# Graph edge stage: the edge weights of a step computed one step sooner, with three message buffers and eight record buffers

### What is the reference?

```python
h = silu(edge_length_embedded @ W_mlp1 / sqrt(10))      # edges x 100
ew = h @ W_mlp2 / sqrt(100)                             # edges x 256
wa, wb, wc, wd = ew[:, :64], ew[:, 64:128], ew[:, 128:192], ew[:, 192:]
g0, g1 = f0[edge_src], f1[edge_src]                     # gathered rows
y0, y1 = edge_attr[:, 0], edge_attr[:, 1:4]
m0a = wa * g0 * y0[:, None]
m0b = wb * einsum('eum,em->eu', g1, y1) / sqrt(3)
m1a = wc[:, :, None] * g0[:, :, None] * y1[:, None, :]
m1b = wd[:, :, None] * g1 * y0[:, None, None]
s_mid = segment_sum(concat([m0a, m0b], 1), edge_dst)
v_mid = segment_sum(concat([m1a, m1b], 1), edge_dst)
```

### What was edited?

TensorE's turn becomes: weights of step n+1, hidden layer of n+2, sums of n-1. ScalarE's turn becomes: silu of n+2, scalings of n, weighted one-hot of n+1. VectorE flushes the sums of step n-3 where it flushed those of n-2. Messages have three buffers. Records have eight, and their load for step n waits for the hidden layer of n-4 and for messages and scalings of n-8, where it waited for messages and scalings of n-4. The second message-sized room comes from other tiles: `dot` and one `hot` now lie in weight tiles that are no longer needed. The instructions of a step stay the same.

```diff
-        self.n, self.k, self.pieces, self.len = n, n % 4, pieces, GC // pieces
+        self.n, self.k, self.e, self.pieces, self.len = n, n % 4, n % 8, pieces, GC // pieces
...
-        el, edge = four("el", [P, GE], f32r), four("edge", [P, GC, REC], i32)
+        el, edge = four("el", [P, GE], f32r), [m.sb(f"edge{k}", [P, GC, REC], i32) for k in range(8)]
...
-        msg = [left[:, k * GC * MSG:(k + 1) * GC * MSG].rearrange("p (c n) -> p c n", c=GC) for k in range(2)]
+        msg = [left[:, k * GC * MSG:(k + 1) * GC * MSG].rearrange("p (c n) -> p c n", c=GC) for k in range(3)]
...
+        dot = [w[:, :].rearrange("p (c n) -> p c n", c=GC) for w in (K.w_nodeA, K.w_nodeB)]
+        hot = [left[:, k * GC * P:(k + 1) * GC * P].rearrange("p (c n) -> p c n", c=GC) for k in range(3)]
+        hot.append(K.w_qT[:, :, :].rearrange("p z n -> p (z n)").rearrange("p (c n) -> p c n", c=GC))
...
-                sp.wait_ge(c["messages"], n + 1)
-                sp.wait_ge(c["scaled"], n + 1)
+                if n >= 4:
+                    sp.wait_ge(c["hidden"], n - 3)
+                if n >= 8:
+                    sp.wait_ge(c["messages"], n - 3)
+                    sp.wait_ge(c["scaled"], n - 3)
...
             silu(0, 0)
+            silu(1, 1)
             weighted(STEPS[0])
-            for st in STEPS[1:]:
-                silu(st.n, st.k)
-                scalings(st.n - 1, (st.k - 1) % 4)
-                weighted(st)
-            scalings(NI - 1, (NI - 1) % 4)
+            for n in range(NI):
+                if n + 2 < NI:
+                    silu(n + 2, (n + 2) % 4)
+                scalings(n)
+                if n + 1 < NI:
+                    weighted(STEPS[n + 1])
...
-                if n >= 2 and STEPS[n - 2].pieces > 2:
-                    flushes += homes(STEPS[n - 2], STEPS[n - 2].early, STEPS[n - 2].pieces)
-                elif n >= 2:
-                    flushes += homes(STEPS[n - 2], 0, STEPS[n - 2].pieces)
-                if n >= 1 and STEPS[n - 1].pieces > 2:
+                if n >= 3 and STEPS[n - 3].pieces > 2:
+                    flushes += homes(STEPS[n - 3], STEPS[n - 3].early, STEPS[n - 3].pieces)
+                elif n >= 3:
+                    flushes += homes(STEPS[n - 3], 0, STEPS[n - 3].pieces)
+                if n >= 2 and STEPS[n - 2].pieces > 2:
                     now = max(len(flushes), 1)
-                    flushes += homes(STEPS[n - 1], 0, STEPS[n - 1].early)
+                    flushes += homes(STEPS[n - 2], 0, STEPS[n - 2].early)
...
             hidden(STEPS[0])
             weights(0, 0)
             hidden(STEPS[1])
-            for st in STEPS[1:]:
-                weights(st.n, st.k)
-                if st.n >= 2 and STEPS[st.n - 2].early < STEPS[st.n - 2].pieces:
-                    sums(STEPS[st.n - 2], STEPS[st.n - 2].early, STEPS[st.n - 2].pieces)
-                if st.n + 1 < NI:
-                    hidden(STEPS[st.n + 1])
-                sums(STEPS[st.n - 1], 0, STEPS[st.n - 1].early)
-            sums(STEPS[NI - 1], 0, STEPS[NI - 1].pieces)
+            weights(1, 1)
+            hidden(STEPS[2])
+            for n in range(1, NI + 1):
+                if n + 1 < NI:
+                    weights(n + 1, (n + 1) % 4)
+                if n >= 2 and STEPS[n - 2].early < STEPS[n - 2].pieces:
+                    sums(STEPS[n - 2], STEPS[n - 2].early, STEPS[n - 2].pieces)
+                if n + 2 < NI:
+                    hidden(STEPS[n + 2])
+                sums(STEPS[n - 1], 0, STEPS[n - 1].early)
```

More of the change, by code:

```diff
@@ L780 @@
 STEPS = step_list()
+if any(st.pieces > 2 for st in STEPS[-3:]):
+    raise ValueError("the last steps are flushed whole")
 def load_values(nc, engine, table, first, count, top):
@@ L808, in edges @@
         left = room[:, 4 * GC * D:]
-        msg = [left[:, k * GC * MSG:(k + 1) * GC * MSG].rearrange("p (c n) -> p c n", c=GC) for k in range(2)]
[L810 to L813, removed]
+        msg = [left[:, k * GC * MSG:(k + 1) * GC * MSG].rearrange("p (c n) -> p c n", c=GC) for k in range(3)]
+        left = left[:, 3 * GC * MSG:]
+        dot = [w[:, :].rearrange("p (c n) -> p c n", c=GC) for w in (K.w_nodeA, K.w_nodeB)]
+        hot = [left[:, k * GC * P:(k + 1) * GC * P].rearrange("p (c n) -> p c n", c=GC) for k in range(3)]
+        hot.append(K.w_qT[:, :, :].rearrange("p z n -> p (z n)").rearrange("p (c n) -> p c n", c=GC))
         ps_e = [m.ps(f"edge{k}", 2) for k in range(2)]
@@ L834, in _ @@
                     at = slice(j * st.len, (j + 1) * st.len)
-                    sp.dma_start(edge[k][:, at, :].rearrange("p c n -> p (c n)"),
+                    sp.dma_start(edge[st.e][:, at, :].rearrange("p c n -> p (c n)"),
                                  A["edge"][bass.ds(t, 1), :, 0:st.len * REC].rearrange("a p n -> (a p) n")).then_inc(here, 16)
@@ L849, in _ @@
                         out=rows[k][:, j, :], out_offset=None, in_=K.table_d.rearrange("t p d -> (t p) d"),
-                        in_offset=bass.IndirectOffsetOnAxis(ap=edge[k][:, j, 0:1], axis=0)).then_inc(gathered[k], 16)
+                        in_offset=bass.IndirectOffsetOnAxis(ap=edge[st.e][:, j, 0:1], axis=0)).then_inc(gathered[k], 16)
             nc.clear_and_free_semaphores(K.settled)
@@ L859, in silu, with scalings @@
                                      scale=1 / math.sqrt(BAS)).then_inc(c["act"], 1)
-            def scalings(n, k):
+            def scalings(n):
                 act.wait_ge(c["outer"], n + 1)
-                g = msg[k % 2]
+                g = msg[n % 3]
                 for j in range(GC):
@@ L866, in scalings @@
                         x = nc.scalar.activation(g[:, j, D + MUL * (i + 1):D + MUL * (i + 2)], g[:, j, 2 * D:MSG],
-                                                 ACT.Identity, scale=y[k][:, j, 1 + i:2 + i])
+                                                 ACT.Identity, scale=y[n % 8][:, j, 1 + i:2 + i])
                 x.then_inc(c["scaled"], 1)
@@ L876, in weighted @@
                         act.wait_ge(c["hot"], st.order + (j // st.len + 1))
-                    x = nc.scalar.activation(hot_y[k % 2][:, j, :], hot[k][:, j, :], ACT.Identity, scale=y[k][:, j, 0:1])
+                    x = nc.scalar.activation(hot_y[k % 2][:, j, :], hot[k][:, j, :], ACT.Identity, scale=y[st.e][:, j, 0:1])
                 x.then_inc(c["hot_y"], 1)
@@ L916, in one_hot @@
                                        K.item_base[:, st.at + j:st.at + j + 1],
-                                       edge[k][:, at, 1:2].to_broadcast([P, st.len, P]),
+                                       edge[st.e][:, at, 1:2].to_broadcast([P, st.len, P]),
                                        ALU.add, ALU.is_equal).then_inc(c["hot"], 1)
@@ L924, in by_attributes @@
                 v.tensor_tensor(dot3[:, :, :, :], rows[k][:, :, MUL:D].rearrange("p c (i u) -> p c i u", i=3),
-                                y[k][:, :, 1:4].unsqueeze(3).to_broadcast([P, GC, 3, MUL]),
+                                y[n % 8][:, :, 1:4].unsqueeze(3).to_broadcast([P, GC, 3, MUL]),
                                 ALU.mult).then_inc(c["dot3"], 1)
@@ L936, in products @@
             def products(n, k):
-                f, g = rows[k], msg[k % 2]
+                f, g = rows[k], msg[n % 3]
                 w = ps_e[k % 2][:, :].rearrange("p (c b u) -> p c b u", c=GC, b=4)
@@ L970, in _ @@
             products(NI - 1, (NI - 1) % 4)
-            for st in STEPS[NI - 2:]:
+            for st in STEPS[NI - 3:]:
                 for f in homes(st, 0, st.pieces):
@@ L1002, in sums @@
                         for o, rows_hot in ((0, hot_y[k % 2]), (1, hot[k])):
-                            x = t.matmul(into[:, o * D:(o + 1) * D], rows_hot[:, j, :], msg[k % 2][:, j, o * D:(o + 1) * D],
+                            x = t.matmul(into[:, o * D:(o + 1) * D], rows_hot[:, j, :], msg[n % 3][:, j, o * D:(o + 1) * D],
                                          start=j % st.len == 0 and o == 0, stop=(j + 1) % st.len == 0, skip_group_check=True)
```

### What does the profiler show before the change?

How to read it: one execution, slowest core, us unless ns; L and a number is a source line. 1 busy time by engine, 2 the same in 40 slices (tenths; PEclk the granted TensorE clock), 3 DMA queues, 4 the chain that set the end, 5 groups by cost and what they waited for, 6 DMA issues and landing times. The chain is left out here.

```text
span 4108.1 us, 60111 instructions
## 1 busy us (share of the span) xinstructions
PE 3471.2 (84%) x15915; PEld 2943.8 (72%) x15915; DVE 2695.0 (66%) x5057; ACT 2625.7 (64%) x8258; POOL 2271.4 (55%) x2140
## 2 busy tenths in 40 slices
PE   6987898878797888888878878887888968999998
PEld 5876776766676777677766767676676856888887
DVE  7865776766676777676766766675675665556541
ACT  6675676756676666676766756675665536767752
POOL 5645566655565656555655556555563564544533
PEclk8998999989998999999989989899898988999999
DMA  7843233323232333333322323233232645445444
GB/s 237 271 164 85 77 89 86 90 77 87 78 96 74 91 86 90 84 88 85 95 80 81 84 83 89 81 86 85 78 88 82 133 101 165 126 127 148 127 117 137
DMA packets 322440, 434.31 MB, mean 106 GB/s; under 512 B 129227, under 2 KB 249751, under 8 KB 313943
## 3 DMA queue, kind: packets, MB, share of 16 engines
q0 software_dynamic: 105936, 253.72, 23.0%
q1 hardware_dynamic: 216199, 177.13, 14.5%
HBM read 366.03 MB, written 64.59 MB: 105 GB/s over the span
## 5 line engine op out<-in xcount | busy, mean ns | idle before, releaser
L848 POOL DMA_INDIRECT k_x<-gather_table,edges_edge x1612 | 1673.1, 1038 | 1204.5 <-DMA edges_el<-el_parts 606.0
L866 ACT ACTIVATE k_x<-k_x,edges_edge 128x64 f32<-128x64 f32 x4836 | 1197.8, 334 | 83.4 <-DVE k_x L940 62.8
L989 PE MATMUL edges_ps_edge<-k_w_e,edges_hT 100*128 100x256 f32 x3224 | 874.6, 419 | 442.9 <-ACT edges_hT L858 351.4
L989 PEld LDWEIGHTS edges_ps_edge<-k_w_e,edges_hT 100*128 100x128 f32 x3224 | 665.7, 210 | 584.2 <-issue 441.0
L1003 PE MATMUL edges_ps_sum<-k_x,edges_hot_y 128*128 128x256 f32 x3224 | 989.5, 389 | 56.6 <-issue 56.4
L1003 PE MATMUL edges_ps_sum<-k_x 128*128 128x256 f32 x3224 | 974.9, 384 | 10.4 <-issue 10.1
L877 ACT ACTIVATE edges_hot_y<-k_x,edges_edge 128x128 f32<-128x128 f32 x1612 | 512.4, 389 | 499.7 <-remote 309.9
L1003 PEld LDWEIGHTS edges_ps_sum<-k_x,edges_hot_y 128*128 128x128 f32 x3224 | 628.9, 197 | 178.7 <-issue 83.6
L905 DVE TENSOR_TENSOR accumulators<-accumulators,edges_ps_sum 128x512 f32 x477 | 326.8, 685 | 610.1 <-remote 346.4
L1003 PEld LDWEIGHTS edges_ps_sum<-k_x 128*128 128x128 f32 x3224 | 623.8, 194 | 105.1 <-issue 15.7
L858 ACT ACTIVATE edges_hT<-edges_ps_hidden 100x512 f32<-100x512 f32 x403 | 238.1, 591 | 392.1 <-remote 270.2
(11 more groups left out here) (328 smaller groups left out, 4407.8 us busy)
## 6 DMA issues: line engine op xcount, KB each, us to landing
k_x<-in_w SPq DMA_DIRECT2D x64, 1024.0 KB
k_x<-gather_table,edges_edge POOLq DMA_INDIRECT x1612
el_parts<-nodes_el_parts SPq DMA_DIRECT2D x41, 384.0 KB
edges_el<-el_parts SPq DMA_DIRECT2D x355, 40.0 KB
edges_el<-el_parts SPq DMA_DIRECT2D x425, 20.0 KB
nodes_el<-in_el SPq DMA_DIRECT2D x41, 192.0 KB
k_x<-in_x SPq DMA_DIRECT2D x7, 896.0 KB, 11.1
residual<-nodes_res SPq DMA_DIRECT2D x49, 128.0 KB
```

Source lines behind the costliest of these rows:

```text
L848: nc.gpsimd.indirect_dma_start(out=rows[k][:, j, :], out_offset=None, in_=K.table_d.rearrange("t p d -> (t p) d"), in_offset=bass.Indirect ...
L866: x = nc.scalar.activation(g[:, j, D + MUL * (i + 1):D + MUL * (i + 2)], g[:, j, 2 * D:MSG], ACT.Identity, scale=y[k][:, j, 1 + i:2 + i])
L989: x = t.matmul(ps_e[k % 2][:, j * 256:(j + 1) * 256], hT[k % 2][:, j * P:(j + 1) * P], K.w_e2[:, :], start=True, stop=True)
```

### How fast was the old version?

| what | value |
|---|---|
| three executions | 4117.7, 4108.33, 4074.64 us (median 4108.33) |
| profiled execution: time, and its span | 4109.88 us, 4108.1 us |
| busy share of the span: TensorE, VectorE, ScalarE, GpSimd | 84%, 66%, 64%, 55% |
| steps in the whole program (hidden-layer matmuls, L983) | 403 |
| steps in the stretch 1000 to 2000 us (same matmuls) | 144 |
| TensorE busy, 1000 to 2000 us | 840.47 us, mean granted clock 0.92 |
| VectorE, ScalarE, GpSimd busy, 1000 to 2000 us | 708.99, 676.00, 596.09 us |

### What did the forecast say?

The prediction took TensorE to bound the edge stage at 5.42 us per undisturbed step, with pauses on top. It counted 45 to 50 us gained from waits before the sums and nothing for earlier records, giving 4060 us, range 3965 to 4120.

### Faster or slower?

Faster: a run takes 5.7% less time than it did.

The changed kernel takes 3866.71 us (median of ten executions, 3840.08 to 3876.94) against 4095.57 us before (ten executions, 4074.64 to 4122.84). The ratio is 0.9434, with a 95% interval of 0.9403 to 0.9466. The profiled execution has a span of 3861.6 us; before it was 4108.1 us. The time is gained in the edge stage: from the first hidden-layer matmul to the last pass 2618.0 us (277.2 to 2895.2), and before 2872.5 us (274.4 to 3146.9).

A forecast was written before the change was run, and what follows sets the result against it.

The forecast's parts named there:

- The quiet step bounds the stage at 5.42 us: Edge stage: undisturbed, TensorE is the bound, 5.42 us between hidden-layer matmuls; 144 steps took 6.94 us each, the rest pauses.
- The 98.0 us of waits for silu mostly stay, since that loop keeps its slack: Edge stage, TensorE: the loop hidden layer, silu, next weights keeps its slack, so 98.0 us of silu waits mostly stay.
- Nothing for the earlier records, since VectorE hardly waits for gathers: Edge-stage loads: records loaded earlier were counted as no gain, since the vector engine hardly waits for gathers.
- The slack between scalings and sums grows from 1.65 to about 7.1 us: Quiet edge step: one more step for weights, products, scalings, sums lifts slack before the sums from 1.65 to about 7.1 us.
- 45 to 50 us from the waits before the sums: Edge stage: TensorE's wait before the sums, 83 us in 403 steps, shrinks by a little over half, 45 to 50 us.
- The way to the other side, earlier loads that stretch the late signals: Edge stage: earlier loads crowd transfers, stretch 30 late signals by 1 us: 84 us more, 4190 us; chance of slower 0.09.

### Why was the prediction wrong?

The prediction was 4060 us with a range of 3965 to 4120; the change took 3866.71 us. The direction was right, and the size was off by a factor of nearly five: 45 to 50 us of gain were counted, from the median of 4108.33 us known then, and 229 us came, from 4095.57 us.

**The main cause.** The records that are loaded earlier, not the new order, carry most of it. With eight record buffers and the earlier load alone the kernel before became 4.5% faster (ratio 0.9547); with the new order, three message buffers and later flush but the old load condition 0.6% (0.9938); all together 5.7% (0.9434). They act on the silences: stretches of over 1 us in which a matmul that should signal has ended by its record, and no completion signal of TensorE is recorded, so that the engines waiting for it stand still. Silences come with gathers: with half of each step's gathers left out they fell from 909 us in all to 42, and TensorE's idle stretches from 515.5 us to 27.5.

A silence doesn't go on for long once GpSimd stops. The seven kernels with all their gathers hold almost 700 stretches of over 3 us between two gathers, and no silence reaches more than 3.3 us into one, though a stop that waits for messages would last as long as the silence does. Silences of the same lengths laid at random would reach over 2.7 us into one 32 times in the kernel before and 20 times in the changed kernel; those recorded did so 2 times and never. So how many gathers GpSimd may still start without a fresh signal caps the silence.

With late records GpSimd had fallen behind, the finished messages (VectorE's products) allowed it 5.5 more gathers on average, and 34 times TensorE stood idle for 6 us and more (310.3 us). With early records it is near its limit (2.1), the missing messages stop it, and 3 such stretches are left (23.0 us), two of them at the start of the stage. That the cap alone is worth most of this is shown by a kernel with the old load condition in which only GpSimd's lead is shortened from four steps to three: it became 3.3% faster (0.9667, interval 0.9588 to 0.9746), with 5 such stretches. Whether the rest of the 4.5% is also the cap isn't shown.

**The quiet step bounds the stage at 5.42 us.** Right. It takes 5.41 us in the changed kernel, and with half the gathers the whole stage ran at that pace (2200.6 us for 403 steps).

**The 98.0 us of waits for silu mostly stay, since that loop keeps its slack.** This step failed. The loop did keep its slack, yet the waits fell to 73.6 us in a stretch that holds more steps, and in the whole program from 351.4 to 188.2 us. I took the late signals as given from outside, so many of such a length. In truth the length of the long ones depends on the kernel: on how far GpSimd can run on. The longest wait for silu was 12.0 us and is 5.6 us.

**Nothing for the earlier records, since VectorE hardly waits for gathers.** This step failed most. It asks only who waits for gathers, not what gathers do to others. The term that was put at nothing measured 4.5%, the largest of all. The trace before had a hint, though no proof: GpSimd waited 171.9 us for records in 1000 us, and it went on issuing gathers through pauses such as that of 1060 to 1073 us. Also, with the order alone VectorE does wait for gathers, 239.4 us, so the premise didn't survive the change either.

**The slack between scalings and sums grows from 1.65 to about 7.1 us.** Wrong as told. In a quiet step of the changed kernel the scalings end at 1438.76 us and their sums start at 1440.52, 1.76 us later. ScalarE's own order ties scalings to a hidden layer one turn before the sums, as before. What gained a step is VectorE: ScalarE's idle time before its scalings, 83.4 us before, mostly for VectorE's products, is 0.0 us after, by the two profile pages (the row after: line, instructions, count, busy us, mean ns, idle us before):

```profile
L871 ACT ACTIVATE k_x<-k_x,edges_edge 128x64 f32<-128x64 f32 x4836 | 1195.6, 339 | 0.0
```

**45 to 50 us from the waits before the sums.** Near the mark once the records are early, and in part by luck: from the earlier records alone to the whole change is 1.1 points, 0.9547 to 0.9434, or about 46 us of 4095.57, give or take about half a point. TensorE's wait before the sums fell from 29.6 to 14.6 us in 1000 us. But the slack that was to bring this didn't grow, and the wait itself moved otherwise: from 350 to 2700 us it was 55.7 us before, 94.9 us with the earlier records alone and 40.6 us with the whole change. The order alone gave 0.6% (about 25 us), and the flush has to move with it: with the flush left where it was, TensorE waited 234.2 us for VectorE's messages, and the kernel was at 0.9667, slower than with the earlier records alone.

**The way to the other side, earlier loads that stretch the late signals.** It didn't happen. Silences of 9 us and more fell from 21 to 4; all silences together didn't shrink (909 and 1033 us), but they are more and shorter, and TensorE is idle for less of them.

**What stays open.** Why a silence begins, and why most of them end while gathers go on. In the changed kernel 53 of the 289 silences of 1 to 6 us end while GpSimd starts no gather, 18%, and it starts none in 16% of the stage: these short ones don't depend on its stops. Of the 27 of 6 us and more 20 do, in the kernel before 19 of 52, against 26% of the stage. Which part of a gather holds the signals back (making its descriptors, its transfers, or its own signals) isn't separated. The trace after has one hint: where such a long silence ends in a stop of GpSimd, the signal comes 1.3 to 1.8 us after the record of the last gather in most cases, and in the middle ten of the 20 cases 0.16 to 0.04 us before the end of that gather's last packet. The reverse of the shorter lead, early records with a longer lead, wasn't run; four row buffers don't allow it. Shortening the lead where records were the tighter limit changed nothing (4129.25 us against 4131.25), which says only that this limit wasn't in force.

### What carries over to other kernels?

When engines stand still for a late signal of one engine ("remote") and another engine keeps issuing transfers right through the pause, ask what limits that engine's run-ahead, and try less of it before more buffers: one constant in one wait was worth 3.3% here. A wait for which nobody waits in turn can still matter, since it decides how much work piles up behind it. The deeper pipeline order paid here only when its feeders and the flush were deeper too: 0.6% with late records, and with the early flush a loss of what the earlier records alone had brought (0.9667, not 0.9547).

### What did the runs show of the hardware?

- TensorE's completion signals can stay away while its matmuls are recorded on time: 14.2 us between the recorded end of the weights and their signal, with several signals then arriving within 0.2 us. With two gathers of 128 rows in each step of 512 edges there were 15 silences in the stage, with four 188.
- No such silence went on for more than 3.3 us after GpSimd stopped starting gathers, in seven kernels with almost 700 stops of over 3 us.
- GpSimd's lead shortened by four gathers made the kernel faster, 4024.46 us against 4163.61.
- After a pause the weights ran at half the pace, 3.75 us and not 1.89; the granted clock of 1000 to 2000 us was 0.92 before, 0.95 after the change and 1.00 with half the gathers.
